# An indirect transfer plan on GpSimd: one token tile per step in place of rows of three tiles

## The chip, the cores and the metric

The kernel runs on one core of one Trainium2 chip. The metric is the device time in microseconds of one execution. The engines are named as in the profile: PE (TensorE matmul), PEld (its weight loads), DVE (VectorE), ACT (ScalarE), POOL (GpSimd) and SP (SyncE, which here only issues DMAs).

## What is computed

The reference, cut to what matters, on eight images of 64 channels and 56 x 56 points, in float32:

```python
x = x + conv3x3(group_norm(x, groups=32), weight)
t = tokens(x)                                   # 3136 tokens of 64 channels
t = t + softmax(q @ k.T / 8) @ v                # q, k, v from layer_norm(t)
n = layer_norm(t)
gates, experts = top2(softmax(n @ gate_w + gate_b))     # 2 of 16, gates sum to 1
t = t + sum(gates * ((silu(n @ w1[e]) * (n @ w2[e])) @ w3[e]) for e in experts)
```

Only the two experts that a token picks are worked out. For that, the kernel sorts the tokens of an image by expert through a table in HBM.

## The kernel before, in words

An image's 3136 tokens are cut into seven chunks (numbered 0 to 6) of 448, a chunk into four token tiles of 112. The main loop has one **body** per chunk, `n = 7 * u + c` for image `u` and chunk `c`, both counted from 0. In body n attention of that chunk runs in 25 **steps** (`KEY_TILES`): in each, PE makes the scores of 128 keys against the chunk's 448 queries (L1280 and L1282, which raises the semaphore `s_done`), ACT takes their exponential (L809), and PE weighs the values in groups of four (L1294). Beside it, the next chunk's row maxima are found tile by tile (PE L1257, DVE L964), and other stages of other chunks are laid over the 25 steps by the list `STEPS`: the convolution and first layer norm of the image ahead ("pre"), the second layer norm and the routing of the chunk before ("post"), and the experts of a chunk 11 bodies back. Each engine runs its own copy of this loop, in order, and they meet at semaphores. After body 55 a tail without attention (bodies 56 to 74) finishes the experts of images 6 and 7.

**POOL** has three tasks in a body.

- `norm2` (L668 to L670) and `norm1` (L664 to L666): the power -1/2 of four variances per token, for the second and the first layer norm. Each waits for DVE's variance (`ln2_link`, `ln_link`, raised by L874), which DVE makes at steps 7 and 11. DVE's `apply2` (L1005, at step 8) and `apply1` (L943, at step 14) wait for the result. PE's `turned2` (L1366, step 10) waits for the last DVE instruction of `apply2`, L1008.
- **Scatters** (L625 to L633): two indirect DMAs per token tile write its rows to their sorted places in `sorted_x`. Image u - 1 is scattered during image u. The first one waits until DVE has the places (`slots_ready`, L1084, at step 24 of chunk 0).
- **Gathers** (L646 to L654): two indirect DMAs per tile fetch the experts' results of that tile from `sorted_y` into `got`. A gather waits until all of the image's results are stored (`fy_out`) and until the buffer `got` is free (`c_ready`, raised by DVE L1130).

A tile's two transfers are called a **move**. `At.moves()` lists a body's moves: the scatters of chunks `SCATTERS[c]` (four moves each) and the gathers for the combining in the next body; gathers first in chunk 0, scatters first elsewhere. Before the change a body holds 12 moves in chunks 0, 1 and 2, 8 in chunks 3 and 4, 4 in chunk 5, none in chunk 6 (from image 3 on; earlier images have fewer gathers, and image 7 gathers faster).

Order on POOL in `body` (L677): `norm2` first; three moves; `norm1`; the other moves. Before every third move (`ROW`) POOL waits until 8, 13, 18 and 23 score tiles of the body are done (`ROWS_AT`). Bodies of the tail have no such wait.

What hangs on the moves:

- SP's `load_slice` (L452) brings the sorted tokens to `fx` for the experts. For an image's first chunk it runs in chunk 3 of the next image, waits until all its scatters have landed, and PE's first transpose of them (L1423) stands at step 3 of the following body. On SP, the store of the last experts' results to `sorted_y` (`store_experts`, L494) stands behind that load in chunk 3.
- The gathers in chunk 4 wait for that store.
- DVE's `apply2` overwrites `xn2` of a chunk, so it waits until the same chunk of the image before has been scattered (L1001).

Of the kernel before, what the change touches and what calls it, by code (L numbers as in the profile page):

```python
# [37 lines left out]
ONE = 1  # L38
# [10 lines left out]


LAG = {"pre": -CHUNKS, "post": 1, "experts": CHUNKS + 4}
SCATTERS = ((0,), (1, 2), (3, 4), (5, 6), (), (), ())
ROW, ROWS_AT = 3, (8, 13, 18, 23)
COMBINES = {5: (0, 1), 6: (2,), 8: (3, 4), 9: (5,), 10: (6,)}
COMBINES_LAST = {5: (0, 1), 6: (2, 3), 7: (4, 5), 8: (6,)}
COMBINE_AT, COMBINED_AT = (0, 18, 21), (2, 21, 23)
# [25 lines left out]
KEY_TILES = -(-TOKENS // 128)  # L82
# [10 lines left out]
def wait_apart(engine, sem, value):  # L93

    engine.wait_ge(sem, value)
    engine.nop(nofuse=True)
# [19 lines left out]
class At:  # L116
# [22 lines left out]
    def scatters(self):  # L139

        return [CHUNKS * (self.u - 1) + c for c in SCATTERS[self.c]] if 0 <= self.u - 1 < BATCHES else []

# [98 lines left out]
def build(nc, x, conv_w, wq, bq, wk, bk, wv, bv, gate_w, gate_b, w1, w2, w3, out):  # L241
# [11 lines left out]
    with ctx:  # L253
# [126 lines left out]
        s = {n: ctx.enter_context(nc.semaphore(n)) for n in names}  # L380
# [185 lines left out]
        def _(pool):  # L566
# [51 lines left out]
            def zero(p, c):  # L618
                many = min(SLICE, 2 * ALL_PAIRS - c * SLICE)
                for half in range(2):  # L620
                    g.dma_start(sorted_x[p][c * SLICE * SLOTS:(c * SLICE + many) * SLOTS, half * CHANNELS:(half + 1) * CHANNELS]
                                .rearrange("(t p) c -> p t c", p=SLOTS), fy[0][:, 0:many, :])\
                        .then_inc(s["zeroed"], 16)

            def scatter(m, j):  # L625

                b, c = divmod(m, CHUNKS)
                if j == 0:
                    scatter_waits(m, b)
                for k in range(TOP):  # L630
                    g.indirect_dma_start(  # L631
                        out=sorted_x[b % 2], out_offset=bass.IndirectOffsetOnAxis(ap=slot[:, b % 4, k, c * PER + j:c * PER + j + 1], axis=0),
                        in_=xn2[:, c * PER + j, :, :].bitcast(f32).rearrange("p a c -> p (a c)"), in_offset=None).then_inc(s[f"scattered{m % 2}"], 16)  # L633
# [12 lines left out]
            def gather(k, j):  # L646
                b, c = divmod(k, CHUNKS)
                if j == 0:
                    gather_waits(k, b)
                tile = c * PER + j  # L650
                for m in range(TOP):
                    g.indirect_dma_start(  # L652
                        out=got[k % 2][m][:, j, :], out_offset=None, in_=sorted_y[b % 2],
                        in_offset=bass.IndirectOffsetOnAxis(ap=slot[:, b % 4, m, tile:tile + 1], axis=0)).then_inc(s[f"gathered{k % 2}"], 16)  # L654
# [9 lines left out]
            def norm1(at):  # L664
                wait_apart(pool, s["ln_link"], ONE + (at.index("pre") + 1) * 6)
                g.tensor_tensor(ln_s[:, 3, :], ln_s[:, 2, :], minus_half[0:TILE, :], ALU.pow).then_inc(s["ln_rstd"], 1)  # L666

            def norm2(at):  # L668
                wait_apart(pool, s["ln2_link"], ONE + (at.index("post") + 1) * 6)
                g.tensor_tensor(ln2_s[:, 3, :], ln2_s[:, 2, :], minus_half[0:TILE, :], ALU.pow).then_inc(s["r_rstd"], 1)  # L670

            def group_rstd(b):

                wait_apart(pool, s["gn_var_ready"], ONE + b + 1)
                g.tensor_tensor(gn_rstd[:], gn_var[:], minus_half[:, 0:1], ALU.pow).then_inc(s["gn_rstd_ready"], 1)

            def body(at):  # L677

                if at.n == CHUNKS:
                    pool.wait_ge(s["zeroed"], 4 * 16 * CHUNKS)  # L680
                if at.active("post"):
                    norm2(at)
                later = ROW if len(at.moves()) > ROW and (at.c or at.moves()[0][0] == "gather") else 0
                if later == 0 and at.active("pre"):
                    norm1(at)
                for place, (kind, chunk, j) in enumerate(at.moves()):
                    if later and place == later and at.active("pre"):
                        norm1(at)
                    if place % ROW == 0 and at.attends:

                        wait_apart(pool, s["s_done"], ONE + at.n * KEY_TILES + ROWS_AT[place // ROW])
                    if kind == "scatter":
                        scatter(chunk, j)
                    else:
                        gather(chunk, j)
                if at.n in ZEROS_AT:
                    for k in range(at.n - ZEROS_AT[0], 2 * CHUNKS, len(ZEROS_AT)):
                        zero(*divmod(k, CHUNKS))
                if at.active("stats") and at.c == CHUNKS - 1:
                    group_rstd(at.u + 2)  # L700

            group_rstd(0)
            for at in LEADS:
                norm1(at)
            group_rstd(1)
            iterations(body)


# [866 lines left out]
```

## Time and profile before

| | |
|---|---|
| device time, three runs | 2953.65, 2955.97, 2957.2 us; median 2955.97 us |
| the profiled execution | 2957.76 us, of which 2955.9 us are the span from the first to the last instruction |
| PE busy | 2584.4 us (87%) |
| DVE busy | 1910.8 us (65%) |
| ACT busy | 1290.5 us (44%) |
| POOL busy | 1017.9 us (34%) |
| indirect transfers | 448 of the scatter, 448 of the gather |
| mean granted TensorE clock | 0.955 of full speed |

Busy time is the union of an engine's instructions; issuing a plain DMA is not counted, but an indirect transfer occupies POOL. A body takes 40 to 50 us. PE is busy at 90% or more in nearly every slice from about 150 us to about 2660 us, between the start and the tail.

### The profile page before, as it was taken

To read this page: it belongs to the slowest core of one execution; us is meant where nothing else is said; L and a number is where in the kernel's file an instruction comes from. 1 tells how busy PE (TensorE), PEld (TensorE's weight loads), DVE (VectorE), ACT (ScalarE), POOL (GpSimd) and SP (SyncE) were. 2 spreads that over 40 slices of the span, in tenths; PEclk is the share of its full clock that TensorE was granted. 3 is DMA by queue.
4 is the path that set the end of the run, shared out by engine and by line. 5 is a ranking of instruction groups with operands and counts; after the bars stand their busy time and mean duration, and the time that the engine had idled before them with its cause. 6 is when DMAs were issued, how large, how long until landed. Compare 5 with 4: busy or idle time off the path is not lost.

```text
span 2955.9 us, 46693 instructions
## 1 busy us (share of the span) xinstructions
PE 2584.4 (87%) x13913; PEld 1641.0 (56%) x13913; DVE 1910.8 (65%) x5340; ACT 1290.5 (44%) x2953; POOL 1017.9 (34%) x1091
## 2 busy tenths in 40 slices
PE   4799999999999999999999999999999999996560
PEld 2455555565656566565656566555656656554450
DVE  4677676767667686767767686767776676654231
ACT  1344444444445454444445444444444544442230
POOL 2021014200433054412553055412453044435646
PEclk8899999999999999999999999999999999996685
DMA  2132011111211122111221122111211111112331
GB/s 61 32 90 67 23 32 35 46 35 33 61 47 48 41 59 60 49 46 40 68 59 48 38 59 58 52 48 35 65 54 39 37 48 49 50 40 69 84 89 39
DMA packets 221996, 150.35 MB, mean 51 GB/s; under 512 B 97984, under 2 KB 212416, under 8 KB 221760
## 3 DMA queue, kind: packets, MB, share of 16 engines
q1 hardware_dynamic: 187936, 97.40, 12.4%
q0 software_dynamic: 31168, 46.98, 6.5%
q10 hardware_dynamic: 2656, 2.98, 0.4%
q8 instruction: 128, 2.10, 0.3%
q14 instruction: 108, 0.88, 0.1%
HBM read 82.87 MB, written 63.70 MB: 50 GB/s over the span
## 4 chain that ended last, share of the span: by engine, by line
PE 55%; DVE 17%; issue 8%; POOL 4%; DMA 2%; ACT 1%; SPq 1%; POOLq 0%; ACTq 0%; DVEq 0%
PE ps_o L1294 14%; PE ps_m L1257 8%; PE ps_s L1280 7%; DVE max_part L964 5%; PE ps_s L1282 5%; PE ps_x L1438 5%; PE ps_z L1453 3%; PE ps_z L1320 3%; POOL got L652 2%; PE ps_z L1423 1%; POOL sorted_x L631 1%; PE ps_y L1373 1%; PE ps_y L1357 1%; PE ps_x L1446 1%; DVE got L1125 1%
## 5 line engine op out<-in xcount | busy, mean ns | idle before, releaser
L964 DVE TENSOR_REDUCE max_part<-ps_m 112x1 f32<-112x448 f32 x1568 | 952.1, 621 | 627.6 <-PE ps_m L1257 610.3
L809 ACT ACTIVATE prob<-ps_s 128x448 f32<-128x448 f32 x1400 | 751.7, 541 | 883.9 <-PE ps_s L1282 868.0
L1257 PE MATMUL ps_m<-k_a,q_a 128*112 128x448 f32 (+2 forms) x1792 | 609.8, 371 | 68.2 <-DVE max_part L964 54.5
L1294 PE MATMUL ps_o<-prob,v_s 128*64 128x448 f32 x2800 | 628.6, 557 | 0.0
L1280 PE MATMUL ps_s<-q_a,k_a 128*128 128x448 f32 x1400 | 588.8, 421 | 18.2 <-issue 12.4
L631 POOL DMA_INDIRECT sorted_x<-xn,slot x448 | 432.4, 965 | 235.0 <-issue 186.9
L1282 PE MATMUL ps_s<-q_b,k_a 128*128 128x448 f32 x1400 | 511.5, 365 | 0.0
L652 POOL DMA_INDIRECT got<-sorted_y,slot x448 | 427.9, 955 | 204.5 <-issue 123.2
L670 POOL TENSOR_TENSOR ln_s<-ln_s,minus_half 112x4 f32<-112x4 f32 x56 | 57.9, 1034 | 1248.4 <-DVE ln_s L874 1151.4
L1257 PEld LDWEIGHTS ps_m<-k_a,q_a 128*112 128x112 f32 x1792 | 304.0, 176 | 276.1 <-DVE max_part L964 159.6
L1280 PEld LDWEIGHTS ps_s<-q_a,k_a 128*128 128x128 f32 x1400 | 264.4, 189 | 209.2 <-issue 179.9
L1294 PEld LDWEIGHTS ps_o<-prob,v_s 128*64 128x64 f32 x2800 | 179.8, 137 | 281.9 <-issue 243.0
L1282 PEld LDWEIGHTS ps_s<-q_b,k_a 128*128 128x128 f32 x1400 | 266.0, 190 | 8.3 <-issue 2.6
L1320 PE MATMUL ps_z<-xg,wT 128*64 128x224 f32 x1344 | 147.5, 370 | 2.9 <-ACT xg L722 2.9
L1438 PE MATMUL ps_x<-w_hi,fxT 128*128 x414 | 148.2, 365 | 0.9
L1453 PEld LDWEIGHTS ps_z<-w3s,hidT 128*128 128x128 f32 x828 | 110.3, 190 | 52.5 <-issue 48.3
L772 ACT ACTIVATE fxT<-ps_z 128x256 fp32r<-128x256 f32 x256 | 98.1, 383 | 92.6 <-PE ps_s L1438 55.7
L1453 PE MATMUL ps_z<-w3s,hidT 128*128 x828 | 125.1, 273 | 13.4 <-ACT fxT L772 2.0
L776 ACT ACTIVATE th<-ps_x 128x256 f32<-128x256 f32 x207 | 79.5, 384 | 122.1 <-PE ps_x L1438 119.9
L1423 PE MATMUL ps_z<-ident,fx 128*128 128x128 f32 x512 | 105.5, 290 | 29.4 <-DMA fx<-sorted_x 26.3
L666 POOL TENSOR_TENSOR ln_s<-ln_s,minus_half 112x4 f32<-112x4 f32 x56 | 57.8, 1032 | 185.8 <-DVE ln_s L874 185.0
L1381 PE MATMUL ps_y<-ident,t_out 112*128 112x112 f32 x224 | 36.7, 293 | 96.6 <-DVE t_out L1130 96.5
(180 smaller groups left out, 2949.7 us busy)
## 6 DMA issues: line engine op xcount, KB each, us to landing
fx<-sorted_x SPq DMA_DIRECT2D x48, 384.0 KB
sorted_y<-fy SPq DMA_DIRECT2D x48, 320.0 KB, 3.0
fx<-sorted_x SPq DMA_DIRECT2D x56, 256.0 KB
xh<-in_x SPq DMA_DIRECT2D x96, 126.0 KB, 2.6
sorted_x<-fy POOLq DMA_DIRECT2D x24, 320.0 KB, 5.8
sorted_x<-xn,slot POOLq DMA_INDIRECT x448
got<-sorted_y,slot POOLq DMA_INDIRECT x448
x_now<-in_x SPq DMA_DIRECT2D x112, 56.0 KB, 2.3
```

The lines of the kernel that those rows point to most:

```text
L631: g.indirect_dma_start(out=sorted_x[b % 2], out_offset=bass.IndirectOffsetOnAxis(ap=slot[:, b % 4, k, c * PER + j:c * PER + j + 1], axis=0 ...
L652: g.indirect_dma_start(out=got[k % 2][m][:, j, :], out_offset=None, in_=sorted_y[b % 2], in_offset=bass.IndirectOffsetOnAxis(ap=slot[:, b ...
L809: a.activation(prob[(at.n * KEY_TILES + i) % PROBS][:], ps_s[(at.n * KEY_TILES + i) % 2][:, 0:CHUNK], ACT.Exp).then_inc(s["p_ready"], 1)
L964: v.tensor_reduce(max_part[:, m % PER, m // PER:m // PER + 1], ps_m[m % 2][0:TILE, 0:CHUNK], AX.X, ALU.max).then_inc(s["max_red"], 1)
L1257: done = t.matmul(ps_m[m % 2][0:TILE, first:last], q_a[:, bass.ds(n % QUERIES, 1), j * TILE:(j + 1) * TILE].rearrange("p a c -> p (a c)"), ...
L1280: t.matmul(ps_s[t_of % 2][:, 0:CHUNK], k_a[p][:, keys], q_a[:, now, :].rearrange("p a c -> p (a c)"), start=True, stop=False)
L1282: t.matmul(ps_s[t_of % 2][:, 0:CHUNK], k_a[p][:, keys], q_b[:, now, :].rearrange("p a c -> p (a c)"), start=False, stop=True).then_inc(s[" ...
L1294: t.matmul(ps_o[side:side + CHANNELS, 0:CHUNK], v_s[u % 2][:, i, :], prob[(n * KEY_TILES + i) % PROBS][:], start=(i < 2), stop=(i >= KEY_T ...
L1320: last = t.matmul(ps_z[64 * half:64 * half + 64, 0:CHUNK // 2], wT[:, down, k, :], xg[:, top:top + ROWS // 2, k:k + SIDE], start=(down == ...
L1423: last = t.transpose(ps_z[:, j * SLOTS:(j + 1) * SLOTS], fx[:, 2 * pair + j, :, :].rearrange("p a b -> p (a b)"), ident[:])
L1438: last = t.matmul((ps_x if at.attends else ps_s[f % 2])[:, j * 2 * HIDDEN:(j + 1) * 2 * HIDDEN], fxT[:, j * SLOTS:(j + 1) * SLOTS], w12[pa ...
L1453: last = t.matmul((ps_z if at.attends else ps_m[1])[:, j * CHANNELS:(j + 1) * CHANNELS], hidT[:, j * SLOTS:(j + 1) * SLOTS], w3s[:, bass.d ...
```

## The change

```diff
-SCATTERS = ((0,), (1, 2), (3, 4), (5, 6), (), (), ())
-ROW, ROWS_AT = 3, (8, 13, 18, 23)
+SCATTERS = ((), (0, 1), (2, 3), (4, 5, 6), (), (), ())
+MOVES_AT = (0, 2, 4, 6, 9, 11, 13, 15, 17, 19, 21, 23)
+POWER2_AT, POWER1_AT = 8, 12
...
-                if at.active("post"):
-                    norm2(at)
-                later = ROW if len(at.moves()) > ROW and (at.c or at.moves()[0][0] == "gather") else 0
-                if later == 0 and at.active("pre"):
-                    norm1(at)
-                for place, (kind, chunk, j) in enumerate(at.moves()):
-                    if later and place == later and at.active("pre"):
-                        norm1(at)
-                    if place % ROW == 0 and at.attends:
-
-                        wait_apart(pool, s["s_done"], ONE + at.n * KEY_TILES + ROWS_AT[place // ROW])
+                moves = at.moves()
+                steps = MOVES_AT if len(moves) <= len(MOVES_AT) else [KEY_TILES * k // len(moves) for k in range(len(moves))]
+                powers = [(POWER2_AT if at.attends else 0, "post", norm2), (POWER1_AT, "pre", norm1)]
+                for (kind, chunk, j), step in list(zip(moves, steps)) + [((None, 0, 0), KEY_TILES)]:
+                    while powers and powers[0][0] <= step:
+                        _, stage, power = powers.pop(0)
+                        if at.active(stage):
+                            power(at)
+                    if kind is None:
+                        break
+                    if at.attends:
+
+                        wait_apart(pool, s["s_done"], ONE + at.n * KEY_TILES + step + 1)
                     if kind == "scatter":
                         scatter(chunk, j)
                     else:
```

The k-th move of a body now waits for the scores of step `MOVES_AT[k]`. The two powers stand between the moves at fixed places: `norm2` behind the fourth move (step 6) and ahead of the fifth (step 9), `norm1` behind the sixth (step 11) and ahead of the seventh (step 13). An image's first chunk is no longer scattered in chunk 0; chunk 3 scatters three chunks in place of two. So chunk 0 has 8 moves (gathers), chunks 1, 2 and 3 have 12, chunk 4 has 8, chunk 5 has 4.

## Rows read from the trace of the kernel before

**Rows 1.** The page's busy times, shares of the span and instructions.

```profile
PE 2584.4 (87%) x13913; PEld 1641.0 (56%) x13913; DVE 1910.8 (65%) x5340; ACT 1290.5 (44%) x2953; POOL 1017.9 (34%) x1091
```

**Rows 2.** Busy time by stretch: chunk 3 of images 3, 4 and 2.

```profile
core 0: us, PE busy (x) PEld busy (x) DVE busy (x) ACT busy (x) POOL busy (x), PEclk, DMA share, GB/s
1163.27:1211.51 48.24, 43.79 (x218) 25.83 (x218) 33.97 (x98) 19.68 (x44) 22.24 (x23) 0.93 0.22 60
1498.92:1546.50 47.58, 43.13 (x218) 24.73 (x217) 33.98 (x98) 19.69 (x44) 22.27 (x23) 0.96 0.22 60
831.23:875.64 44.41, 40.82 (x214) 24.09 (x213) 32.62 (x94) 19.32 (x43) 17.69 (x18) 1.00 0.16 43
```

**Rows 3.** Waits by engine: total us, times, longest us.

```profile
DVE ln_c L1005 <- POOL ln_s L670: 43.2, 56, 1.3
...
PE ps_z L1423 <- DMA fx<-sorted_x: 26.3, 3, 24.6
```

**Rows 4.** Group of `apply1` by line: busy us, mean ns, idle before and releaser.

```profile
L943 DVE TENSOR_TENSOR v_s<-ln_c,ln_s 112x252 f32<-112x252 f32 x48 | 19.9, 415 | 2.9 <-POOL ln_s L666 2.3
```

**Rows 5.** Timeline of DVE, image 1, chunk 1.

```profile
start us, us, engine line op out<-in xcount [idle before <-releaser]
449.14 0.17 DVE L874 TENSOR_SCALAR ln_s<-ln_s 112x4 f32<-112x4 f32 x1
...
452.68 0.42 DVE L943 TENSOR_TENSOR v_s<-ln_c,ln_s 112x252 f32<-112x252 f32 x1 [0.55 <-POOL ln_s L666]
```

**Rows 6.** Timeline of DVE, image 3, chunk 3.

```profile
1190.24 0.17 DVE L874 TENSOR_SCALAR ln_s<-ln_s 112x4 f32<-112x4 f32 x1
...
1193.60 0.41 DVE L943 TENSOR_TENSOR v_s<-ln_c,ln_s 112x252 f32<-112x252 f32 x1
```

**Rows 7.** Timeline of POOL, image 3, chunk 3.

```profile
1182.42 1.04 POOL L670 TENSOR_TENSOR ln_s<-ln_s,minus_half 112x4 f32<-112x4 f32 x1 [13.53 <-PE ps_s L1282]
1183.67 1.21 POOL L631 DMA_INDIRECT sorted_x<-xn,slot  x1 [0.21 <-issue]
...
1191.28 1.05 POOL L666 TENSOR_TENSOR ln_s<-ln_s,minus_half 112x4 f32<-112x4 f32 x1
...
1204.01 0.94 POOL L631 DMA_INDIRECT sorted_x<-xn,slot  x1 [0.31 <-issue]
```

**Rows 8.** One line's instructions: ns min/median/max, first and last start.

```profile
L631 POOL DMA_INDIRECT sorted_x<-xn,slot x448: 927/942/1214, 428.4 to 2770.1; - x150
```

**Rows 9.** Timeline of all engines, image 3, chunk 1: a move behind its wait.

```profile
1113.93 0.36 PE L1282 MATMUL ps_s<-q_b,k_a 128*128 128x448 f32 x1
...
1114.66 0.93 POOL L652 DMA_INDIRECT got<-sorted_y,slot  x1 [2.22 <-PE ps_s L1282]
```

**Rows 10.** Timeline of SP's issues, image 3, chunk 3.

```profile
1206.46 0.97 SPq L467 DMA_DIRECT2D fx<-sorted_x  x2
...
1210.78 0.54 SPq L503 DMA_DIRECT2D sorted_y<-fy  x1
```

**Rows 11.** Timeline of PE, image 3: step 23 of chunk 3, first transpose in chunk 4.

```profile
1210.00 0.36 PE L1282 MATMUL ps_s<-q_b,k_a 128*128 128x448 f32 x1
...
1220.89 0.41 PE L1423 MATMUL ps_z<-ident,fx 128*128 128x128 f32 x2
```

**Rows 12.** Chain of waits, tail: start us, us, what.

```profile
2772.50 3.38 DMA fx<-sorted_x
```

**Rows 13.** Timeline, image 3, chunk 1: step 6's scores, `apply2`.

```profile
1083.54 0.36 PE L1282 MATMUL ps_s<-q_b,k_a 128*128 128x448 f32 x1
...
1087.57 1.04 POOL L670 TENSOR_TENSOR ln_s<-ln_s,minus_half 112x4 f32<-112x4 f32 x1 [6.17 <-DVE ln_s L874]
...
1088.71 0.43 DVE L1005 TENSOR_TENSOR ln_c<-ln_c,ln_s 112x256 f32<-112x256 f32 x1 [0.77 <-POOL ln_s L670]
```

**Rows 14.** Timeline, image 7: step 23 of chunk 3; in chunk 4 L1423, L670, L1366.

```profile
2535.76 0.37 PE L1282 MATMUL ps_s<-q_b,k_a 128*128 128x448 f32 x1
...
2543.75 0.41 PE L1423 MATMUL ps_z<-ident,fx 128*128 128x128 f32 x2
...
2553.13 1.04 POOL L670 TENSOR_TENSOR ln_s<-ln_s,minus_half 112x4 f32<-112x4 f32 x1 [20.29 <-DVE ln_s L874]
...
2555.94 0.55 PE L1366 MATMUL ps_y<-ident,xn 112*128 112x112 f32 x4
```

**Rows 15.** Timeline of all engines, image 7, chunk 6.

```profile
2633.63 0.42 DVE L1130 TENSOR_TENSOR t_out<-tc,got 112x256 f32<-112x256 f32 x1
...
2640.98 1.04 POOL L670 TENSOR_TENSOR ln_s<-ln_s,minus_half 112x4 f32<-112x4 f32 x1 [11.88 <-DVE ln_s L874]
...
2645.92 0.55 PE L1366 MATMUL ps_y<-ident,xn 112*128 112x112 f32 x4
```

## The prediction

> **What bounds the kernel now.** I began with the busy times on the page: PE is busy for 2584.4 us of 2955.9, DVE for 65%, POOL for 34% [rows 1]. Then I took single bodies by stretch. Chunk 3 of image 3 lasts 48.24 us with PE busy for 43.79 [rows 2]; the rest of PE's time goes in waits of a microsecond or less. So the main loop goes at PE's pace, and POOL, where the whole change lies, can move the end in two ways only: an answer of POOL that DVE or PE waits for comes at another time, or the pause that it makes lowers PE's clock.
>
> Next the waits, for what POOL and its DMAs cost now. DVE waits 43.2 us for `norm2`'s power, but that is 56 times 0.77, one short wait per body with a longest of 1.3 [rows 3]: POOL stands ready, and DVE waits out the power itself. For `norm1`'s power DVE waited 2.3 us in the whole run [rows 4]. PE waited three times on the load of `fx`, 26.3 us, one of the waits (24.6 us) in the tail [rows 3]. So there is little for a better plan of the moves to win in the loop.
>
> What the moves cost POOL is plain: a transfer takes 0.94 us with 0.31 ahead of it [rows 7], 1.25 from start to start; a move of two takes 2.5. A move that finds POOL idle starts 0.37 us after its scores (they end at 1114.29, it starts at 1114.66 [rows 9]), so its second transfer ends 0.37 + 0.94 + 0.31 + 0.94 = 2.56 us after them.
>
> **What the change removes.** Six transfers stood between `norm2` and `norm1`; now four do. In image 3, chunk 3, DVE's variance was there at 1190.41 [rows 6] and the power came at 1191.28 [rows 7], 0.87 us late. The two transfers less bring it forward by up to 2.5 us, but then it waits for the variance, and DVE reaches `apply1` at 1193.60 out of other work, with no idle time ahead [rows 6]. The gain there is nothing; the cover is DVE's own queue, and without it the gain would be 0.87 us. Only in image 1, whose bodies hold no expert work, did DVE stand idle: 0.55 us in chunk 1 [rows 5], and the same in chunk 2, which is nearly half of the 2.3 us [rows 4]. I take **-1.1 us**, between 0 and -2.3.
>
> The scatter no longer holds POOL at the end of chunk 0 until the places are known. Behind it stood only the next `norm2`, which had 6.17 us to spare in image 3 [rows 13]. Gain: nothing.
>
> **What it adds: waits.** Twelve waits on `s_done` per full body in place of four. Behind each on POOL stand the later moves and the two powers; nobody but DVE and SP hears of it.
>
> *Chunk 1, first four moves.* They are the image's first chunk, and both `norm2` and `apply2` are behind them: `norm2` in POOL's order, `apply2` because it overwrites `xn2`. The fourth move waits for step 6, whose scores end at 1083.90 [rows 13], and ends at 1083.90 + 2.56 = 1086.46; the power was due at 1087.57, `apply2` at 1088.71 [rows 13]. It is 1.1 us early for the power. The landing takes 1.5 us at most (the load of `fx`, which waits for it, went out at 1206.46, 1.51 after the last transfer's end at 1204.95 [rows 7, 10]), which makes 1087.97, 0.7 early. Cost: nothing, by a small margin.
>
> *Chunk 3, last move.* It now waits for step 23, whose scores end at 1210.36 [rows 11]: last transfer over at 1212.92, `fx` issued 1.51 later at 1214.43 in place of 1206.46 [rows 10]. The longest load of `fx` in the chain took 3.38 us [rows 12], so it is there by 1217.81. PE's transpose came at 1220.89 [rows 11]: 3.1 us to spare. Six images are alike. In image 7 the steps are shorter: 2536.13 + 2.56 + 1.51 + 3.38 = 2543.58 against 2543.75 [rows 14], 0.2 us to spare. Cost: nothing.
>
> *Chunk 4, first four moves.* These gathers wait for the store of `sorted_y`, which SP issues behind the two loads of `fx` and one other store, some 1.5 us after the first. In image 7: 2540.20 + 1.5, a landing of at most 3.38, 0.37 to the first transfer and four moves of 2.5 make 2555.5 at the latest; `norm2` was due at 2553.13 [rows 14], so it is up to 2.3 us late. PE's `turned2` followed the power by 2.81 us [rows 14] and nothing covers more. Between 0 and 2.3, I take **+1.3 us**, since the store is smaller than the load whose time I used. In the other images PE takes 10.53 us from step 23 to the transpose where image 7 takes 7.62 [rows 11, 14], 2.9 us more, and the lateness is gone.
>
> *Image 7, chunk 6.* The gathers of a fourth chunk wait for DVE's `t_out`, over at 2634.05 [rows 15]. Now they stand ahead of `norm2`: 2634.05 + 0.37 + 10.0 = 2644.4 where the power was due at 2640.98 [rows 15], 3.4 us late. PE came to `turned2` 4.94 us after the power [rows 15], and 2.81 suffice [rows 14]: 2.1 hidden, 1.3 left. The start after `t_out` may cost more than 0.37; I take **+1.5 us**, between 0 and 3.4.
>
> The tail's moves carry no waits, before or after, and come in the same order (bodies 56 to 59 scatter image 7 with no gather between); its cost stays.
>
> **A rule against the change.** The 448 scatter transfers lie between 927 and 1214 ns, median 942 [rows 8], most of them beside a busy DVE. The Trainium skill, "SBUF — State Buffer", section "Who interferes with whom", says that DVE's copies and scalar operations in a two-port mode shut GpSimd out of the shared port for the whole instruction; "A bandwidth-pool intuition that's wrong" on the same page has a transfer beside a copy at about 3100 ns in place of 620. An estimate by that ratio (five times) puts a move at some 12 us in place of 2.5 and the sum well above no change: it would set off the second rival below in every body. The rows show no transfer even a third longer than the median, so I keep 2.5.
>
> **Sum.** -1.1 + 1.3 + 1.5 = +1.7 us. Against the profiled execution's 2957.76 us (its span 2955.9 and 1.86 around it) that is 2959.5; the median shown lies 1.8 lower, so I forecast **2957.7 us**. About 0.2% (5.9 us) is what a measurement here can tell from no change. The bounds of the terms alone give 2953.7 to 2961.7.
>
> **Rivals.** *The clock is given back* (faster). In chunk 3 PE's clock falls to half for some microseconds in images 3 to 7, which shows as 0.93 and 0.96 over the body; in image 2, with one combining less, it stays at 1.00 [rows 2]. That is 0.07 x 48.24 = 3.4 us once and 0.04 x 47.58 = 1.9 four times, 11 us. So near an edge, POOL's quieter second half might be enough: 2957.7 - 11 = 2947. Against it: DVE, for which PE pauses there, works without waiting for POOL [rows 6]. Chance 0.14.
>
> *norm2 behind the fourth move* (slower). If the first four moves end later than I work out, DVE's `apply2` and then PE stand still in chunk 1 of seven images and chunk 4 of five. It decides beyond 1.1 us in chunk 1. A move held up by 2 us there costs 0.9, and as much in chunk 4: 12 x 0.9 = 11 us, 2969; a lowered clock behind the pauses would add to it. For it: margins of 1.1 and 0.7 us worked out from one body. Against it: the transfers' even times [rows 8]. Chance 0.14.
>
> *fx comes late* (slower). Every microsecond beyond 3.1 in chunk 3 costs one per image, and beyond 0.2 in image 7. Two moves behind plan (5.0 us) would cost 6 x 1.9 + 4.8 = 16 us, 2974. POOL has 12 moves and two powers, 12 x 2.5 + 2 x 1.25 = 32.5 us of work in a body of 48, so it keeps up. Chance 0.04.
>
> **The numbers.** The forecast has 0.68. Its range, 2953.7 to 2961.7, with both sides' rivals taken in up to their prices gives 2947 to 2969; that leaves out little more than the late `fx` and a clock that falls in new places. Faster 0.15, within 0.2% 0.68, slower 0.17.
>
> **What would show it.** Right: L631 and L652 in pairs from step 0 on; `norm1`'s power 0.2 us after its variance in every body; no idle time ahead of L943 in image 1; `fx` issued in chunk 3 about 8 us later, with no PE idle time ahead of L1423 outside the tail; in image 7 a longer DVE wait ahead of L1005 in chunks 4 and 6. Wrong: waits of L1005 above 1 us in chunk 1 or in chunk 4 of images 2 to 6, or a body clock of 1.00 in chunk 3 of images 3 to 7, or below 1.00 where it was full.

## The result, and the profile after

The changed kernel takes **2963.81 us** (median of 18 runs, 2958.52 to 2970.41), the kernel before 2956.25 us beside it (18 runs, 2952.88 to 2961.52): a ratio of 1.0024, interval 1.0017 to 1.0031. That is 7.6 us slower, and the whole interval lies above 1; its lower end is below the 0.2% that the prediction took as the least that a measurement here can tell. The time lies inside the forecast range (2947 to 2969), but above the range of the likeliest case (2953.7 to 2961.7): it came out as the slower case, to which the prediction gave 0.17. The profiled execution took 2960.2 us, its span is 2958.5, 2.6 above that of before. It understates the difference: some falls of PE's clock come and go between executions of one kernel (image 5's chunk 5 took 50.02 us in the profile of before, 47.86 in this one), so I compare single bodies, from a body's first scores to the next body's, in several profiles.

The page's busy times, beside [rows 1], then its groups of the moves and the powers (busy us, mean ns, idle before and releasers). Behind the diff every line number of these functions stands 1 or 3 higher: L631 is L632, L652 L653, L666 L667, L670 L671, and on DVE and PE L874 is L877, L943 L946, L1005 L1008, L1366 L1369, L1423 L1426 (in an experiment with added lines up to three more).

```profile
PE 2584.0 (87%) x13913; PEld 1641.9 (55%) x13913; DVE 1906.9 (64%) x5340; ACT 1292.4 (44%) x2953; POOL 1013.6 (34%) x1091
...
L653 POOL DMA_INDIRECT got<-sorted_y,slot x448 | 426.3, 951 | 584.6 <-PE ps_s L1285 320.5
...
L632 POOL DMA_INDIRECT sorted_x<-xn,slot x448 | 430.0, 960 | 509.5 <-PE ps_s L1285 268.9
```

Work and counts are the same. What grew is POOL's waiting for PE's scores ahead of the moves (268.9 us for the scatters and 320.5 for the gathers, 2.1 and 25.1 before), as the change says. The waits by engine (total, times, longest) answer to [rows 3, 4]:

```profile
DVE ln_c L1008 <- POOL ln_s L671: 49.4, 53, 3.7
...
DVE v_s L946 <- POOL ln_s L667: 1.2, 1, 1.2
```

DVE's wait for `norm1`'s power went from 2.3 to 1.2 us: the two waits of image 1 are gone. The wait for `norm2`'s power grew from 43.2 to 49.4, and its longest from 1.3 to 3.7 us. That 3.7 stands in image 7, chunk 6; the one that cost most stands in image 7, chunk 4. Here is that body (span's start in us, busy times, PE's granted clock), and the seven microseconds in it that matter, beside its length before:

```profile
2535.50:2583.80 48.30, 44.02 (x220) 28.79 (x220) 27.13 (x74) 21.57 (x50) 18.02 (x19) 0.93 0.18 47
...
2559.00:2566.00 7.00, 7.00 (x27) 5.13 (x29) 2.79 (x10) 2.52 (x6) 2.58 (x4) 0.52 0.24 66
```

```profile
2537.26:2580.18 42.92, 41.16 (x221) 26.75 (x221) 27.32 (x74) 21.38 (x50) 16.26 (x17) 1.00 0.15 38
```

The second fence is the kernel before: 42.92 us at a full clock. The changed kernel takes 48.30. Of the 5.4 us, 48.30 - 44.02 less 42.92 - 41.16 is 2.5 us more without a matmul; the other 2.9 us is PE being busy for longer, 44.02 in place of 41.16 for the same work, because the granted clock was 0.52 for seven microseconds: 1.2 GHz, the lower of its two levels, for nearly all of them. The chain of waits says how it came to that (start us, us, what):

```profile
2536.42 2.27 DMA sorted_x<-xn,slot
...
2538.85 3.32 DMA fx<-sorted_x
...
2542.42 0.41 PE ps_z L1426 x2
...
2553.55 0.93 POOL got L653
2554.50 1.06 POOL ln_s L671
...
2555.66 0.43 DVE ln_c L1008
...
2557.01 0.57 PE ps_y L1369 x4
```

It runs through the last scatter and its landing into the load of `fx`, and later through the fourth move's second gather and `norm2`'s power into `turned2`. POOL's and SP's timelines put in what lies between (start us, us; in brackets the idle time before and its releaser):

```profile
2536.42 0.94 POOL L632 DMA_INDIRECT sorted_x<-xn,slot  x1 [0.30 <-PE ps_s L1285]
2544.67 0.96 POOL L653 DMA_INDIRECT got<-sorted_y,slot  x1 [7.31 <-DMA sorted_y<-fy]
...
2553.55 0.93 POOL L653 DMA_INDIRECT got<-sorted_y,slot  x1 [0.31 <-issue]
2554.50 1.05 POOL L671 TENSOR_TENSOR ln_s<-ln_s,minus_half 112x4 f32<-112x4 f32 x1
```

```profile
2538.85 0.97 SPq L468 DMA_DIRECT2D fx<-sorted_x  x2
2539.91 0.47 SPq L509 DMA_DIRECT2D out_x<-out_s  x1
2540.58 0.43 SPq L504 DMA_DIRECT2D sorted_y<-fy  x1
```

The gathers wait 7.31 us for the store of `sorted_y`, which SP issues behind the loads of `fx`, which wait for the last scatter. DVE had the variance at 2551.62 (the end of L877); the power started at 2554.50, 2.9 us later. A line of DVE's timeline and three of PE's show the rest:

```profile
2551.45 0.17 DVE L877 TENSOR_SCALAR ln_s<-ln_s 112x4 f32<-112x4 f32 x1
...
2557.01 0.57 PE L1369 MATMUL ps_y<-ident,xn 112*128 112x112 f32 x4 [2.30 <-DVE xn L1011]
...
2563.42 0.57 PE L1285 MATMUL ps_s<-q_b,k_a 128*128 128x448 f32 x1
...
2567.53 0.36 PE L1285 MATMUL ps_s<-q_b,k_a 128*128 128x448 f32 x1
```

PE stands for 2.30 us, and a matmul of the scores (L1285) takes 0.57 us behind it, where the same matmul takes 0.36 from 2567 on.

### The profile page after: what moved, and what is told of

Read it like the earlier page. It is cut to its first block, busy times and chain, and to the rows that moved or that the text cites. A ratio compares the mean times of both kernels' runs of the same rounds, so it can differ in the third digit from the quotient of the medians.

```text
span 2958.5 us, 46922 instructions
## 1 busy us (share of the span) xinstructions
PE 2584.0 (87%) x13913; PEld 1641.9 (55%) x13913; DVE 1906.9 (64%) x5340; ACT 1292.4 (44%) x2953; POOL 1013.6 (34%) x1091
## 4 chain that ended last, share of the span: by engine, by line
PE 55%; DVE 17%; issue 8%; POOL 4%; DMA 2%; ACT 1%; SPq 1%; POOLq 0%; DVEq 0%; ACTq 0%
PE ps_o L1297 14%; PE ps_m L1260 8%; PE ps_s L1283 7%; DVE max_part L967 5%; PE ps_s L1285 5%; PE ps_x L1441 5%; PE ps_z L1456 3%; PE ps_z L1323 3%; POOL got L653 2%; POOL sorted_x L632 1%; PE ps_z L1426 1%; PE ps_y L1376 1%; PE ps_y L1360 1%; PE ps_x L1449 1%; DVE got L1128 1%
## 5 line engine op out<-in xcount | busy, mean ns | idle before, releaser
L653 POOL DMA_INDIRECT got<-sorted_y,slot x448 | 426.3, 951 | 584.6 <-PE ps_s L1285 320.5
L1283 PE MATMUL ps_s<-q_a,k_a 128*128 128x448 f32 x1400 | 589.1, 421 | 19.9 <-issue 13.7
L632 POOL DMA_INDIRECT sorted_x<-xn,slot x448 | 430.0, 960 | 509.5 <-PE ps_s L1285 268.9
L1285 PE MATMUL ps_s<-q_b,k_a 128*128 128x448 f32 x1400 | 511.8, 366 | 0.0
L1285 PEld LDWEIGHTS ps_s<-q_b,k_a 128*128 128x128 f32 x1400 | 266.1, 190 | 8.4 <-issue 2.6
L671 POOL TENSOR_TENSOR ln_s<-ln_s,minus_half 112x4 f32<-112x4 f32 x56 | 58.0, 1036 | 547.3 <-DVE ln_s L877 510.8
L667 POOL TENSOR_TENSOR ln_s<-ln_s,minus_half 112x4 f32<-112x4 f32 x56 | 57.3, 1023 | 239.0 <-DVE ln_s L877 238.8
L1426 PE MATMUL ps_z<-ident,fx 128*128 128x128 f32 x512 | 105.4, 290 | 31.4 <-DMA fx<-sorted_x 29.1
L1323 PEld LDWEIGHTS ps_z<-xg,wT 128*64 128x64 f32 x1344 | 96.1, 143 | 45.9 <-issue 14.9
```

What stands on the lines that cost most here:

```text
L632: g.indirect_dma_start(out=sorted_x[b % 2], out_offset=bass.IndirectOffsetOnAxis(ap=slot[:, b % 4, k, c * PER + j:c * PER + j + 1], axis=0 ...
L653: g.indirect_dma_start(out=got[k % 2][m][:, j, :], out_offset=None, in_=sorted_y[b % 2], in_offset=bass.IndirectOffsetOnAxis(ap=slot[:, b ...
L1283: t.matmul(ps_s[t_of % 2][:, 0:CHUNK], k_a[p][:, keys], q_a[:, now, :].rearrange("p a c -> p (a c)"), start=True, stop=False)
L1285: t.matmul(ps_s[t_of % 2][:, 0:CHUNK], k_a[p][:, keys], q_b[:, now, :].rearrange("p a c -> p (a c)"), start=False, stop=True).then_inc(s[" ...
L1323: last = t.matmul(ps_z[64 * half:64 * half + 64, 0:CHUNK // 2], wT[:, down, k, :], xg[:, top:top + ROWS // 2, k:k + SIDE], start=(down == ...
L1426: last = t.transpose(ps_z[:, j * SLOTS:(j + 1) * SLOTS], fx[:, 2 * pair + j, :, :].rearrange("p a b -> p (a b)"), ident[:])
```

## The experiments

Two explanations stood open: that `norm2` is late in chunk 4 because the order on POOL puts it behind gathers that wait for the store (the second rival's mechanism, in chunk 4 alone), or that the time comes from many small things (POOL's transfers beside DVE, chunks 1, 3 and 6). The table gathers what the runs below showed. Its columns: the median, the ratio to the kernel before, measured beside it (medians 2956.25, 2956.50 and 2956.68), with its interval, how far `norm2`'s power started behind its variance in image 7, chunk 4, that body's length, and the seven chunk 4 bodies of images 1 to 7 together, the last three from one profile each.

| kernel | median us | ratio | power late | image 7 chunk 4 | chunk 4, all |
|---|---|---|---|---|---|
| before | 2956.25 | | 0.15 | 42.91 | 320.4 |
| changed | 2963.81 | 1.0024 (1.0017 to 1.0031) | 2.89 | 48.28 | 327.3 |
| changed again | 2962.12 | 1.0018 (1.0009 to 1.0027) | 2.53 | 47.50 | 325.9 |
| store first | 2956.82 | 1.0004 (0.9995 to 1.0013) | 0.15 | 43.59 | 321.2 |
| chunk 4 in its old order | 2957.01 | 1.0001 (0.9992 to 1.0010) | 0.15 | 43.59 | 320.5 |
| `norm2` behind the fifth move | 2991.75 | 1.0117 (1.0102 to 1.0133) | 4.98 | 50.34 | 354.5 |
| old order in image 7 only | 2959.02 | 1.0014 (1.0005 to 1.0023) | 0.15 | 43.50 | 322.8 |
| chunk 3's moves earlier | 2958.56 | 1.0010 (1.0001 to 1.0019) | 0.15 | 43.02 | 320.6 |
| store first, `norm2` first in chunk 6 | 2956.39 | 1.0003 (0.9995 to 1.0012) | 0.15 | 43.33 | 320.6 |

**The changed kernel again**, with no edit, beside the next three on one chip (the last three experiments ran on another).

> The changed kernel itself, for a second profile. Theory A (in chunk 4 the first four gathers wait for the store of sorted_y, which now leaves only behind the last scatter of step 23 and the loads of fx, and norm2 stands behind them): norm2's power again late by 0.3 to 1.1 us in chunk 4 of images 2 to 6 and by some 2.9 us in image 7, with a PE wait of about 2.3 us ahead of turned2 there and a lowered clock behind it; 5 to 9 us above the kernel before. Theory B (the moves in steps 0 to 7 disturb DVE or the clock all over the loop): the time lost lies spread over the bodies and not in chunk 4. If the result of the first comparison was luck of the clock: within 3 us of the kernel before.

Measured: 2962.12 us (11 runs) against 2956.50, ratio 1.0018, interval 1.0009 to 1.0027. The sign holds on a second chip; the two measurements put the loss at 5.6 and 7.6 us. Image 7's chunk 4 is late again:

```profile
2539.50:2587.00 47.50, 43.81 (x221) 29.53 (x221) 27.26 (x74) 21.67 (x50) 17.89 (x19) 0.93 0.19 48
```

The granted clock is 0.93 over the body, as in the first profile: PE stood for 2.11 us ahead of `turned2` here, and the clock fell with it again.

**The store ahead of the loads.** On SP, in chunk 3 alone, the store of `sorted_y` is issued ahead of the load that waits for the last scatter; POOL keeps the new order.

```diff
+                if not at.attends or at.c == 3:
+                    store_experts(at)
                 load_slice(at, 0)
...
-                store_experts(at)
+                if at.attends and at.c != 3:
+                    store_experts(at)
```

> On SP, in chunk 3, the store of sorted_y goes ahead of the load of fx, so it leaves when the experts' results are there (step 12 or so) and not behind the last scatter. Theory A: gathers of chunk 4 start at step 0, norm2's power is 0.15 us behind its variance in chunk 4 of every image, no PE wait ahead of turned2 in image 7's chunk 4: 6 to 8 us below the changed kernel, 1 us below to 1 us above the kernel before. Theory B: no gain, still 5 to 9 us above the kernel before.

Measured: 2956.82 us, ratio 1.0004, interval 0.9995 to 1.0013: the loss is gone, with every wait that the change put on POOL still there. SP's and POOL's timelines in image 7 show the store well ahead of the loads, and gathers that start right behind the scatters:

```profile
2520.75 0.38 SPq L504 DMA_DIRECT2D sorted_y<-fy  x1
2543.29 0.97 SPq L468 DMA_DIRECT2D fx<-sorted_x  x2
```

```profile
2540.85 0.94 POOL L632 DMA_INDIRECT sorted_x<-xn,slot  x1 [0.30 <-PE ps_s L1285]
2542.10 0.97 POOL L653 DMA_INDIRECT got<-sorted_y,slot  x1 [0.30 <-issue]
...
2554.78 0.93 POOL L653 DMA_INDIRECT got<-sorted_y,slot  x1 [0.30 <-issue]
2556.44 1.04 POOL L671 TENSOR_TENSOR ln_s<-ln_s,minus_half 112x4 f32<-112x4 f32 x1 [0.72 <-DVE ln_s L877]
```

In brackets ahead of the power now stands the variance: POOL waits for DVE, as it did before the change, not the other way round. What held the gathers was the store's place in SP's queue. The gain over the changed kernel is 5.3 us where 6 to 8 were expected, and one body does not follow the expectation: in image 3 the power is still 1.04 us late, behind a pause that the last section tells of.

**Chunk 4 on POOL in its old order.** In chunk 4 alone the steps and powers are as before, in all other chunks as changed.

```diff
                 powers = [...]
+                if at.attends and at.c == 4:
+                    steps = (7, 7, 7, 12, 12, 12, 17, 17)[:len(moves)]
+                    powers = [(0, "post", norm2), (8, "pre", norm1)]
```

> Only chunk 4 goes back to the order of before on POOL: norm2, three moves from eight score tiles on, norm1, three from thirteen, two from eighteen. The store of sorted_y still leaves late. Theory A: norm2 is on time again, 5 to 8 us below the changed kernel, within 2 us of the kernel before. Theory B: 1 us at most of a gain.

Measured: 2957.01 us, ratio 1.0001, interval 0.9992 to 1.0010. Chunk 4 holds the loss; what the changes in the other chunks gain and cost comes to nothing that this measurement sees. The body of image 7 is at its full clock again:

```profile
2539.40:2582.99 43.59, 41.24 (x220) 26.70 (x220) 27.33 (x74) 21.38 (x50) 17.78 (x19) 1.00 0.20 52
```

**`norm2` behind the fifth move in chunk 4**, to set the price of lateness: one more move ahead of the power, 2.5 us.

```diff
                 powers = [...]
+                if at.attends and at.c == 4:
+                    powers[0] = (10, "post", norm2)
```

> Chunk 4 alone: norm2 one move further back, behind the fifth move instead of the fourth (a dose of 2.5 us more). Theory A: the power comes 3 to 3.6 us behind its variance in images 2 to 6 and 5.4 us in image 7, PE waits about 2.5 us more in each of six bodies and the clock falls behind most of these waits: 15 to 35 us above the changed kernel. Theory B: no more than 3 us above it.

Measured: 2991.75 us (4 runs), ratio 1.0117, interval 1.0102 to 1.0133: 35 us slower than before and 30 slower than the changed kernel, for 2.5 us more ahead of the power in each image. Two bodies show why, chunk 4 of image 4 and of image 7, and then PE's wait in image 3:

```profile
1554.30:1605.46 51.16, 46.56 (x250) 31.52 (x250) 30.67 (x85) 22.86 (x53) 18.72 (x20) 0.93 0.22 54
2564.60:2614.94 50.34, 43.96 (x221) 29.55 (x221) 27.21 (x74) 21.62 (x50) 17.68 (x19) 0.93 0.18 45
```

```profile
1238.51 0.57 PE L1371 MATMUL ps_y<-ident,xn 112*128 112x112 f32 x4 [3.07 <-DVE xn L1013]
```

In images 2 to 6 the power started 3.5 to 3.6 us late, PE stood for 3.1 us, and the clock fell with it in each. The five bodies took 257.9 us where before they took 231.2: 5.3 us each, of which PE's standing is 2.7 (4.6 without a matmul in place of 1.9) and the lower clock the rest. With image 7's 7.4 us, the seven chunk 4 bodies are 34.1 us longer than before, nearly all of the 35.

**Image 7's chunk 4 alone in its old order**: the third experiment's edit under `at.n == ALL - 3`.

> The order of before in chunk 4 of image 7 alone; images 2 to 6 keep the changed order. Theory A with the cost where the traces put it (4.6 to 5.4 us in image 7, 0.5 to 0.7 in each of the other images whose norm2 is late): 4 to 6 us below the changed kernel, still 0.5 to 3 us above the kernel before. If the small waits of the other images cost more than their length: no more than 3 us of a gain.

Measured: 2959.02 us, ratio 1.0014, interval 1.0005 to 1.0023, against 2956.68 beside it. By medians image 7 gives back 3.1 us of the changed kernel's 2962.12, less than the 4 to 6 expected, and images 2 to 6 hold the other 2.0 down to 2957.01. The times don't settle this split: the ratios, 1.0014 here and 1.0018 for the changed kernel, lie closer than the medians, and their intervals overlap. In the profiles most of the loss stands in image 7: its body is 4.0 us shorter than in the second profile of the changed kernel, and chunk 4 of all images still has 2.3 us more than in the third experiment (322.8 against 320.5).

**Chunk 3's moves earlier**, so that the last scatter, and with it `fx` and the store, go out sooner.

```diff
+                if at.attends and at.c == 3:
+                    steps = (0, 2, 3, 5, 6, 9, 10, 12, 13, 15, 16, 18)[:len(moves)]
```

> The twelve scatters of chunk 3 closer together (from step 0 to step 18 in place of 23); chunk 4 unchanged. Theory A: the last scatter lands some 9 us sooner, the loads of fx and the store of sorted_y leave in chunk 3, the gathers start at step 0 of chunk 4 and norm2 is on time: 5 to 8 us below the changed kernel, within 2 us of the kernel before. If the cost comes from moves ahead of norm2 as such, in whatever chunk: no gain, since chunk 3 now has five moves ahead of norm2, and chunk 4 still four.

Measured: 2958.56 us, ratio 1.0010, interval 1.0001 to 1.0019. In image 7 the gathers start at 2541.20 and end in time for the variance; chunk 4 is back at 320.6. So the last scatter's step in chunk 3 is the other end of the same chain. The gain over the changed kernel is 3.6 us where 5 to 8 were expected, and some 1.9 us stays against before. In this profile chunk 6 of image 7 is 2 us longer than in the second experiment's (42.0 against 40.0): PE's clock fell there (0.96 over the body, 1.00 there), and PE waited 0.9 us longer for `t_out`. Whether other executions show that too, and with it the cause of the 1.9 us, is not settled.

**The store first, and `norm2` first in image 7's chunk 6**: the second experiment's edit and this one.

```diff
+                if at.n == ALL - 1:
+                    powers[0] = (0, "post", norm2)
```

> The store ahead of the load as in the second experiment, and norm2 ahead of the gathers in image 7's chunk 6, the other place where the prediction has it late (by 3.4 us there, a PE wait of up to 1.5). If that wait reaches the end: 0.5 to 1.5 us below the second experiment, some 1 us below the kernel before. If it is hidden by the tail's own waits: the same as the second experiment within 0.5 us.

Measured: 2956.39 us, ratio 1.0003, interval 0.9995 to 1.0012. Chunk 6 of image 7 here, and in the second experiment:

```profile
2625.60:2664.25 38.65, 34.55 (x186) 20.86 (x185) 13.72 (x52) 20.07 (x50) 15.15 (x17) 1.00 0.19 50
```

```profile
2630.60:2670.64 40.04, 34.75 (x186) 20.73 (x185) 13.78 (x52) 20.22 (x50) 15.13 (x17) 1.00 0.19 48
```

It is 1.4 us shorter, 1.2 of it time in which PE stood (38.65 - 34.55 against 40.04 - 34.75), as an edit that takes the power out from behind the gathers should give. The medians of the two kernels (2956.39 and 2956.82) lie closer than that, within the 0.5 us expected if the tail hid the wait, and their intervals overlap; so the times don't show whether the gain reaches the end. This version loses nothing against the kernel before, but it doesn't beat it.

## Why the prediction was right and where it failed

The measured time lies in the range because the range took in the price of the second rival, `norm2` behind the fourth move; the likeliest case missed it. Most of the time went where the sum has its term "Chunk 4, first four moves", but that term was sized at a quarter of what it came to.

**Right: PE's pace, and what the change removes.** Chunk 1 of image 1 took 39.85 us in place of 40.47, and chunk 2 39.83 in place of 40.47, 1.3 us together where 1.1 was taken [rows 4, 5]. DVE's `apply1` has no idle time ahead of it there:

```profile
452.78 0.41 DVE L946 TENSOR_TENSOR v_s<-ln_c,ln_s 112x252 f32<-112x252 f32 x1
```

In images 2 to 6 the power now starts 0.15 us behind its variance and the bodies gain nothing by it, as forecast [rows 6].

**Right in cost, wrong in one margin: chunk 1.** `norm2` started 0.15 us behind its variance in images 3 to 6 and 0.68 in image 7, so the power's margin of 1.1 us held but for the last image. The landing's margin of 0.7 did not hold. In the first profile `apply2` waited for the scatter and not for the power in images 3, 6 and 7 (1.17, 1.19 and 1.47 us; 0.77 is what the power alone costs). In image 3 POOL's last transfer is over at 1085.92, and DVE starts 2.24 us behind it, where the prediction had a landing of 1.5 "at most", read from one load:

```profile
1084.98 0.94 POOL L632 DMA_INDIRECT sorted_x<-xn,slot  x1 [0.30 <-issue]
```

```profile
1088.16 0.42 DVE L1008 TENSOR_TENSOR ln_c<-ln_c,ln_s 112x256 f32<-112x256 f32 x1 [1.17 <-DMA sorted_x<-xn,slot]
```

It cost little: PE stood for 0.26 us behind it in image 7, and none of these bodies is more than 0.3 us longer than before in the first profile. In the other seven profiles of the new order chunk 1 of image 7 is 1.3 to 1.7 us longer, at a clock of 0.96; there the clock fell ahead of `norm2`, behind a wait of PE for DVE's row maxima of 1.7 to 2.1 us, which the profile before has too (1.77 us, no fall). Whether the new order brings this fall isn't shown.

**Right: the transfers' price.** The transfers kept their time, 942 ns in the median for the scatters, as in [rows 8]:

```profile
L632 POOL DMA_INDIRECT sorted_x<-xn,slot x448: 926/942/1192, 429.1 to 2773.0; - x150
```

So the rule of the Trainium skill, "SBUF — State Buffer", section "Who interferes with whom", decided nothing here: the longest scatter took 1.19 us, 1.21 in the trace of before. (One pause ahead of a gather is told of at the end.)

**Right: chunk 3's last move, but for image 7.** `fx` was issued at 1213.84 in place of 1206.46 in image 3 [rows 10], and PE's transpose waited for it in no image ahead of the last. In image 7 the margin was put at 0.2 us [rows 14]; PE waited 0.26 us there in the first profile and 0.48 in the third experiment's. It is a cost of half a microsecond at most, not nothing.

**Right in its wait: image 7's chunk 6.** The power came 2.5 us late in the first profile and 3.8 in the six others that have `norm2` behind these gathers, where 3.4 was worked out. PE's wait ahead of `turned2` was 1.1 to 1.2 us in those six, and nothing in the first profile, where 1.3 was worked out [rows 15]. This is the second experiment's:

```profile
2649.68 0.57 PE L1369 MATMUL ps_y<-ident,xn 112*128 112x112 f32 x4 [1.18 <-DVE xn L1011]
```

The body itself grew by less: by 0.5 and 1.4 us in the two profiles of the changed kernel, both with a clock of 0.96, and by 0.3 to 0.5 in the four at full clock. PE's wait for `t_out` earlier in the same body was 1.9 to 2.0 us in all six, 2.7 before. The forecast took 1.5.

**Wrong: "Chunk 4, first four moves", in two of its statements.** For image 7, the bound of 2.3 us was too low. From step 23's scores (2534.40) to the power (2554.50) it took 20.1 us where the working made 19.4 of it: the scatter began 0.77 us behind its scores and not 0.37, the store went out 1.7 us behind the loads and not 1.5, and it landed and let the gathers start in 4.1 us and not 3.75. I had taken 1.3 since "the store is smaller than the load whose time I used"; it is, but a store behind these loads took as long as the load. Where the profile tells it, in the fourth experiment's image 3, the store landed 3.4 us after its issue (1218.91), and the first gather started 0.9 us behind that (1223.19), not 0.37. More than that, the term priced lateness at lateness: PE's wait was 2.30 us, and the lower clock behind it cost 2.9 us more. I named that ("a lowered clock behind the pauses would add to it") and left it out of the sum. The term came to +5.4 us in the first profile and +4.6 in the second, in place of +1.3.

For the other images I wrote that "2.9 us more, and the lateness is gone". It wasn't: `norm2` came 0.41, 0.92, 1.08, 0.65 and 0.97 us behind its variance in images 2 to 6. DVE's wait in image 3:

```profile
1231.09 0.43 DVE L1008 TENSOR_TENSOR ln_c<-ln_c,ln_s 112x256 f32<-112x256 f32 x1 [1.55 <-POOL ln_s L671]
```

The 2.9 us were read off PE's transpose, but the power is due when DVE's variance is there, and that lay only 2.6 us later behind step 23 than in image 7 (1229.01 - 1209.15 = 19.9 against 2551.62 - 2534.40 = 17.2). The chain was 1.4 us longer than worked out: some 0.7 as in image 7, and the rest mostly by a pause of 0.81 us in place of 0.30 in front of the eighth gather. These five bodies are 1.6 us longer together in the first profile and 1.0 in the second.

**The sum**, then, in the first profile: -1.3 (image 1), +5.4 (image 7, chunk 4), +1.6 (images 2 to 6, chunk 4) and +0.5 (image 7, chunk 6) make +6.2; in the second, -1.2, +4.6, +1.0 and +1.4 make +5.8. The medians gave +7.6 and +5.6. The forecast had +1.7. That the sums come so near is partly luck: the first profile's own execution was only 2.4 us longer than the profiled one before, because other bodies had fewer falls of the clock.

**The rivals.** *norm2 behind the fourth move* is what happened, in chunk 4 of six images, with the clock's fall in image 7; in chunk 1 `apply2` waited, but for the landing, and its 0.9 us for each of twelve bodies is not how the cost was spread. The signs of being wrong that the prediction named did show: waits of `apply2` above 1 us in chunk 1 (images 3, 6 and 7) and in chunk 4 of images 2 to 6 (1.04 to 1.71 us), and a clock below 1.00 where it was full (image 7, chunk 4). *The clock is given back* came true in one body at a time and not as a whole: in the first profile chunk 3 of image 6 is at full clock,

```profile
2170.10:2215.91 45.81, 41.30 (x218) 24.43 (x218) 33.74 (x97) 19.71 (x44) 24.95 (x26) 1.00 0.18 50
```

and in the second that of image 3, but image 3 shows 0.96 after 0.93 in the first, image 4 0.96 as before [rows 2], image 5 0.93 after 0.96, and the seven chunk 3 bodies vary between 317.2 and 321.1 us over the profiles of changed kernels, around the 319.6 of before. *fx late* came to half a microsecond in one image.

## What to carry to other kernels

A wait that is moved delays not only what stands behind it on its own engine: follow it through the DMA that it releases, into whatever the issuing queue sends after that, and back to the engine that waits for the last of these. Work out the due time from the instruction that truly needs the answer, in each kind of body, and not from a neighbour's. Where PE is the bound, a wait of two or three microseconds is worth about twice its length here, since PE ran at half clock for some microseconds behind it; when one link can be cut, as by issuing an independent store ahead of loads that wait, that gives back the loss and leaves the rest of the order as it is.

## What the runs showed of the hardware

PE stopped eight times for 2.1 to 4.5 us ahead of `turned2` in chunk 4: once in each profile of the changed kernel, six times in the fourth experiment's. Each time the granted clock fell to half for some microseconds, beginning between 0.8 us ahead of the stop's end and 2.1 behind it (0.90 to 0.97 over bodies that show 1.00 without the stop), and in image 7 that fall cost as much as the stop itself: 2.9 us against 2.5. A shorter stop did not always bring it: the one of 1.7 to 2.1 us in chunk 1 of image 7 stands in all nine profiles, and the clock fell behind it in seven.

The stores of 128 KB (one per image) landed in 2.0 us in the median in the second experiment, which issues them ahead of the loads of `fx`, and in 3.1 in the fourth, where they go out behind them. In the changed kernel image 7's goes out 1.7 us behind 640 KB of loads, and its gathers start 4.1 us after its issue. The rate over 2538 to 2546, in 40 slices, shows what moved meanwhile:

```profile
GB/s 179 0 0 0 0 0 0 0 0 64 205 138 205 266 335 351 346 330 341 366 357 316 268 254 214 126 24 1 0 0 0 0 82 0 0 0 0 0 0 0
```

From 2540.8 on, just behind the store's issue, the rate stays above 310 GB/s for 1.6 us, and the last of it is over at 2543.4; the gathers start 1.3 us behind that. That the store shares the rate with the loads fits its longer landing; the profile does not tell their data apart.

One thing stays open. In chunk 4 of image 3 the second transfer of the fourth move stands behind a pause of 0.5 to 1.9 us in place of 0.3, in both profiles of the changed kernel and in five variants, mostly with DVE's variance named as its releaser:

```profile
1230.59 0.94 POOL L653 DMA_INDIRECT got<-sorted_y,slot  x1 [1.88 <-DVE ln_s L877]
```

This is the second experiment's. The same place in image 7 shows 0.30. Nothing that the profile lists ties this transfer to the variance, and I have not tried it by itself.
